# Cross-attention and experts: float32r splits for queries and output projection, and new orders at both ends

## The edit

Wq and Wo are split by GpSimd into a high half rounded to float32r and the remainder (`wH`, `wL`), in the first two iterations. The transposed normalised input (from batch 2 on) and the transposed attention output (all batches) are written by ScalarE as a float32r high half, and VectorE subtracts it from PSUM to get the low half (`x_low`, `norm_low`). The two products then have three float32r passes each instead of one float32 product. At the start, VectorE's `ln1_apply(1)` goes behind the first maxima of batch 0, the second maxima follow it, and the clearing of the expert bias operands on GpSimd goes from the first iteration to the third. At the end, the routing of the last two batches, the second phase's scatter and its block table come a few blocks sooner.

```diff
...
 xT = sb("xT", [P, KC, T])
+xH = sb("xH", [P, KC, T], F32R)
+xL = sb("xL", [P, KC, T], F32R)
+wH = sb("wH", [P, 2, KC, D], F32R)
+wL = sb("wL", [P, 2, KC, D], F32R)
 qH = sb("qH", [P, 3, KC, T], F32R)
...
 on = sb("on", [P, TH, D])
-oT = sb("oT", [P, KC, T])
+oH = sb("oH", [P, KC, T], F32R)
+oL = sb("oL", [P, KC, T], F32R)
 st2 = sb("st2", [P, TH, 6])
...
 NCONST = 12
-NLATE = 15
+NLATE = 12
...
     sp.wait_ge(s("d_ebs"), 16)
-    sp.wait_ge(s("c_late"), NLATE)
+    sp.wait_ge(s("c_ebp"), 2 + E // 2)
     for n in range(2):
...
         pool.iota(xr[:, :, C_ID].bitcast(I32), pattern=[[P, NT]], base=0, channel_multiplier=1).then_inc(n, 1)
-        pool.memset(oner[:, :].bitcast(F32), 0.0).then_inc(n, 1)
-        pool.memset(ebp[:, :, :].bitcast(F32), 0.0).then_inc(n, 1)
-        pool.wait_ge(n, NLATE - 3)
-        pool.memset(oner[0:2, :].bitcast(F32), 1.0).then_inc(n, 1)
+        pool.wait_ge(n, NLATE - 2)
         pool.affine_select(out=utri[:, :], in_=utri[:, :], compare_op=ALU.is_gt, fill=0.0,
...
                            base=0, pattern=[[1, E], [-1, E]], channel_multiplier=0).then_inc(n, 1)
+
+    def bias_operands():
+        n = s("c_ebp")
+        pool.memset(oner[:, :].bitcast(F32), 0.0).then_inc(n, 1)
+        for e in range(0, E, 2):
+            pool.memset(ebp[:, e:e + 2, :].bitcast(F32), 0.0).then_inc(n, 1)
+        pool.wait_ge(n, 1)
+        pool.memset(oner[0:2, :].bitcast(F32), 1.0).then_inc(n, 1)
...
+    def split_weights(n, w):
+        pool.wait_ge(s(f"d_w{w}"), 16)
+        pool.tensor_copy(wH[:, n, :, :], w_nat[:, w, :, :]).then_inc(s("g_wH"), 1)
+        pool.wait_ge(s("g_wH"), n + 1)
+        pool.tensor_tensor(wL[:, n, :, :], w_nat[:, w, :, :], wH[:, n, :, :].bitcast(F32),
+                           ALU.subtract).then_inc(s("g_wL"), 1)
+
     rsqrt1(0)
...
         if i == -1:
+            split_weights(0, 0)
             output_bias()
+        if i == 0:
+            split_weights(1, 3)
+        if i == 1:
+            bias_operands()
         if 0 <= C < B:
...
     rsqrt2(B - 1)
-    for j in range(1, 6):
+    for j in range(1, 4):
         store_block(j)
     scatter(B - 2)
-    for j in range(6, 9):
-        store_block(j)
+    store_block(4)
     scatter(B - 1)
-    for j in range(9, NB):
+    for j in range(5, NB):
         store_block(j)
...
+        if b >= 2:
+            pe.wait_ge(s("v_xL"), b - 1)
+            pe.wait_ge(s("g_wL"), 1)
         for m in range(KC):
-            t = full(PJk[:, m, :], lambda k: w_nat[:, 0, k, m * P:(m + 1) * P], lambda k: xT[:, k, :])
+            cols = slice(m * P, (m + 1) * P)
+            if b < 2:
+                t = full(PJk[:, m, :], lambda k: w_nat[:, 0, k, cols], lambda k: xT[:, k, :])
+            else:
+                t = three(PJk[:, m, :], [lambda k: wH[:, 0, k, cols], lambda k: wL[:, 0, k, cols]],
+                          [lambda k: xH[:, k, :], lambda k: xL[:, k, :]])
         t.then_inc(s("p_q"), 1)
...
     def c_project(b):
-        pe.wait_ge(s("a_oT"), b + 1)
+        pe.wait_ge(s("v_oL"), b + 1)
         if b == 0:
-            pe.wait_ge(s("d_w3"), 16)
+            pe.wait_ge(s("g_wL"), 2)
             pe.wait_ge(s("c_late"), NLATE)
...
             pe.matmul(PJk[:, h, :], onesb[:, :], bo3[:, :], start=True, stop=False)
+            half = slice(h * P, (h + 1) * P)
             for k in range(KC):
-                t = pe.matmul(PJk[:, h, :], oT[:, k, h * P:(h + 1) * P], w_nat[:, 3, k, :],
-                              start=False, stop=(k == KC - 1))
+                pe.matmul(PJk[:, h, :], oH[:, k, half], wH[:, 1, k, :], start=False, stop=False)
+                pe.matmul(PJk[:, h, :], oH[:, k, half], wL[:, 1, k, :], start=False, stop=False)
+                t = pe.matmul(PJk[:, h, :], oL[:, k, half], wH[:, 1, k, :], start=False, stop=(k == KC - 1))
         t.then_inc(s("p_op"), 1)
...
                 pe.wait_ge(s("d_ebp"), 32)
-                pe.wait_ge(s("c_late"), NLATE)
+                pe.wait_ge(s("c_ebp"), 2 + E // 2)
                 pe.wait_ge(s("d_e"), 16 * KC)
...
                     a_keys(A)
+                    mx(M, 1)
             if f == 1:
...
                 if i == -1:
-                    mx(M, 1)
-                    a_values(A)
+                    turn_max(M)
             if f == 5:
...
                     a_queries(A)
+                if i == -1:
+                    a_values(A)
             if f == 6:
...
                     c_project(C)
-                if isM:
+                if isM and i >= 0:
                     read("v_slot", R - 1)
...
     c_project(B - 1)
+    c_hidden_turn(B - 2)
     block_step(3)
-    c_hidden_turn(B - 2)
+    c_logits(B - 2)
     block_step(4)
-    c_logits(B - 2)
     block_step(5)
+    pe.wait_ge(s("a_hT"), B - 1)
+    r_ranks(B - 2)
+    c_hidden_turn(B - 1)
     block_step(6)
-    pe.wait_ge(s("a_hT"), B - 1)
-    c_hidden_turn(B - 1)
-    r_ranks(B - 2)
+    c_logits(B - 1)
     block_step(7)
-    c_logits(B - 1)
     block_step(8)
-    block_step(9)
-    block_step(10)
     r_ranks(B - 1)
-    for j in range(11, NB + 2):
+    for j in range(9, NB + 2):
         block_step(j)
...
             act.wait_ge(s("p_q"), b)
-        act.activation(xT[:, :, :], PJ[:, :], ACT.Copy).then_inc(s("a_xT"), 1)
+        act.activation(xT[:, :, :] if b < 2 else xH[:, :, :], PJ[:, :], ACT.Copy).then_inc(s("a_xT"), 1)
...
             act.wait_ge(s("p_op"), b)
-        act.activation(oT[:, :, :], TR[:, :], ACT.Copy).then_inc(s("a_oT"), 1)
+        act.activation(oH[:, :, :], TR[:, :], ACT.Copy).then_inc(s("a_oT"), 1)
...
                     keys_masked_high(A)
+                    max_copy(M)
                 if A + 1 < B:
...
             if f == 5:
+                if isC:
+                    norm_high(C)
                 if isR:
                     gate_exp(R)
-                if isC:
-                    norm_high(C)
                 if isA:
...
                     out_copy(i, 1)
-                if i == -1:
-                    max_copy(M)
                 if isA:
...
     block_copy(2)
+    hidden_high(B - 2)
     block_copy(3)
-    hidden_high(B - 2)
     block_copy(4)
     hidden(B - 1)
+    gate_exp(B - 2)
     block_copy(5)
-    gate_exp(B - 2)
+    hidden_high(B - 1)
     block_copy(6)
-    hidden_high(B - 1)
     block_copy(7)
-    block_copy(8)
     gate_exp(B - 1)
-    for j in range(9, NB):
+    for j in range(8, NB):
         block_copy(j)
...
         i.then_inc(s("v_qL"), 1)
+
+    def x_low(b):
+        v.wait_ge(s("a_xT"), b + 1)
+        if b >= 3:
+            v.wait_ge(s("p_q"), b)
+        v.tensor_tensor(xL[:, :, :], PJk, xH[:, :, :].bitcast(F32), ALU.subtract).then_inc(s("v_xL"), 1)
+
+    def norm_low(b):
+        v.wait_ge(s("a_oT"), b + 1)
+        if b >= 1:
+            v.wait_ge(s("p_op"), b)
+        v.tensor_tensor(oL[:, :, :], TRk, oH[:, :, :].bitcast(F32), ALU.subtract).then_inc(s("v_oL"), 1)
...
     queries_low(0)
-    ln1_apply(1)
     v.wait_ge(s("d_bv"), 16)
...
                     maxima(M, 0)
+                    ln1_apply(A)
                     keys_low(A)
+                    maxima(M, 1)
                 if 0 <= R - 1:
...
             if f == 4:
-                if i == -1:
-                    maxima(M, 1)
-                    values(A)
                 if A + 1 < B:
                     ln1_stats(A + 1)
+                if isA and A >= 2:
+                    x_low(A)
             if f == 5:
...
                     ln1_apply(A + 1)
+                if isC:
+                    norm_low(C)
                 if isA:
                     queries_low(A)
+                if i == -1:
+                    values(A)
             if f == 6:
...
     hidden_offset(B - 2)
-    block_step(0)
-    block_step(1)
+    norm_low(B - 1)
     block_step(2)
...
     block_step(3)
-    block_step(4)
     hidden_offset(B - 1)
     route_logits(B - 2)
+    route_choice(B - 2)
+    block_step(4)
     block_step(5)
-    route_choice(B - 2)
+    slots(B - 2)
     block_step(6)
-    slots(B - 2)
+    route_logits(B - 1)
+    route_choice(B - 1)
     block_step(7)
-    route_logits(B - 1)
     block_step(8)
-    route_choice(B - 1)
+    slots(B - 1)
+    block_rows(1)
     block_step(9)
     block_step(10)
-    slots(B - 1)
-    block_rows(1)
-    block_step(11)
-    block_step(12)
     block_experts(1)
-    for j in range(13, NB + 2):
+    for j in range(11, NB + 2):
         block_step(j)
...
```

More of the change, by code:

```diff
@@ L175, in xattn_moe_kernel @@
         for n in ("d_w0 d_w1 d_w2 d_w3 d_e d_bqk d_mk d_bv d_bias d_z0 d_z1 d_c0 d_c1 d_sc0 d_sc1 d_ebs d_ebp "
-                  "c_pool c_late c_warm c_dve a_T a_mk a_kbH a_kbL "
-                  "g_r1 g_r2 p_xT p_q p_k p_v p_st p_pv p_mx p_T p_ot p_on p_op p_hT p_lg "
+                  "c_pool c_late c_ebp c_warm c_dve a_T a_mk a_kbH a_kbL "
+                  "g_r1 g_r2 g_wH g_wL v_xL v_oL p_xT p_q p_k p_v p_st p_pv p_mx p_T p_ot p_on p_op p_hT p_lg "
```

## The computation

```python
q = (layernorm(x) @ Wq.T + bq); k = ctx @ Wk.T + bk; v = ctx @ Wv.T + bv
scores = q_h @ k_h.T / sqrt(16)              # per head, -inf where masked
x = x + (softmax(scores) @ v) @ Wo.T + bo
hs = layernorm(x)
probs = softmax(hs @ router_w + router_b)
e = argmax(probs); gate = probs[e]
x = x + gate * (hs @ expert_w[e] + expert_b[e])
```

## Where the time went without the edit

| | us | share of the span |
|---|---|---|
| profiled execution | 224.7 | |
| its span | 222.8 | 100% |
| TensorE matmul busy | 194.8 | 87% |
| TensorE weight load busy (overlaps the matmuls) | 135.7 | 61% |
| VectorE busy | 136.1 | 61% |
| ScalarE busy | 110.5 | 50% |
| GpSimd busy | 69.4 | 31% |

### Its profile

One profiled execution on the slowest core, in us unless ns is written; L12 is line 12 of the kernel. 1 busy time (PEld: TensorE's weight loads), 2 busy tenths in 40 slices (PEclk: granted clock), 3 DMA queues, 4 the chain that ended last, 5 costly groups with the idle time before them and its releaser, 6 DMA issues.

```text
span 222.8 us, 4949 instructions
## 1 busy us (share of the span) xinstructions
PE 194.8 (87%) x1652; PEld 135.7 (61%) x1652; DVE 136.1 (61%) x471; ACT 110.5 (50%) x243; POOL 69.4 (31%) x103
## 2 busy tenths in 40 slices
PE   6969896999999999999999899889699595997760
PEld 2646564666676766757767556556588483875540
DVE  4588765768668877885973874984656373223230
ACT  2546775674775676586487456276234211113100
POOL 6260810010110230131040040040436574675472
PEclk9999999999999999999999999999999969799997
DMA  6899900190000020020020020024874813887110
GB/s 218 292 358 357 308 3 3 52 333 2 0 3 0 4 96 3 0 99 0 3 96 0 3 82 16 0 97 145 249 297 134 262 53 118 263 251 241 40 39 0
DMA packets 15161, 25.18 MB, mean 113 GB/s; under 512 B 2686, under 2 KB 7069, under 8 KB 15136
## 3 DMA queue, kind: packets, MB, share of 16 engines
q1 hardware_dynamic: 11698, 16.65, 23.6%
q0 software_dynamic: 2720, 6.32, 7.6%
q10 hardware_dynamic: 720, 1.91, 2.5%
HBM read 14.33 MB, written 12.37 MB: 120 GB/s over the span
## 4 chain that ended last, share of the span: by engine, by line
PE 71%; DVE 12%; ACT 5%; issue 4%; DMA 2%; POOL 1%; another core or an unknown queue 1%; POOLq 0%; SPq 0%; ACTq 0%; DVEq 0%
PE ps L419 13%; PE ps L598 12%; PE ps L529 6%; PE ps L489 6%; DVE nm L1040 6%; PE ps L485 5%; PE ps L413 5%; PE ps L582 5%; PE ps L459 5%; PE ps L500 4%; PE ps L463 3%; ACT pr L724 2%; PE ps L596 2%; DMA ctxs<-in_ctx_dram 2%; PE ps L513 1%
## 5 line engine op out<-in xcount | busy, mean ns | idle before, releaser
L724 ACT ACTIVATE pr<-ps 120x512 f32<-120x512 f32 x64 | 33.1, 602 | 18.5 <-PE ps L489 18.5
L1040 DVE TENSOR_REDUCE nm<-ps 128x4 bf16<-128x480 f32 x64 | 37.5, 647 | 5.0 <-PE ps L463 5.0
L362 POOL DMA_INDIRECT out_dram<-ob,hb x30 | 29.5, 985 | 20.2 <-DVE ob L1073 12.0
L598 PE MATMUL ps<-ew,bT 128*128 x120 | 33.0, 400 | 0.0
L1073 DVE SCALAR_TENSOR_TENSOR ob<-ps,hb 128x256 f32<-128x256 f32 x30 | 14.2, 481 | 28.6 <-PE ps L598 20.5
L717 ACT ACTIVATE bT<-ps 128x256 f32<-128x256 f32 x30 | 10.9, 381 | 40.0 <-PE ps L582 27.7
L348 POOL TENSOR_TENSOR rs<-ve,mhalf 128x2 f32<-128x2 f32 x8 | 5.7, 708 | 75.1 <-DVE ve L922 75.1
L598 PEld LDWEIGHTS ps<-ew,bT 128*128 128x128 f32 x120 | 22.1, 203 | 1.9
L324 POOL TENSOR_TENSOR rs<-ve,mhalf 128x2 f32<-128x2 f32 x8 | 5.6, 706 | 45.0 <-DVE ve L922 42.0
L357 POOL DMA_INDIRECT rows_by_expert<-xr,slot x16 | 16.0, 1001 | 7.4 <-DVE slot L1007 4.1
L500 PE MATMUL ps<-pr,va 120*32 120x256 f32 x256 | 17.5, 386 | 0.7 <-ACT pr L724 0.5
(11 more groups left out here) (139 smaller groups left out, 359.6 us busy)
## 6 DMA issues: line engine op xcount, KB each, us to landing
hb<-rows_by_expert SPq DMA_DIRECT2D x30, 257.0 KB
rows_by_expert<-zer SPq DMA_DIRECT2D x2, 2056.0 KB, 11.9
xr<-in_x_dram SPq DMA_DIRECT2D x8, 256.0 KB, 4.3
ew<-in_expert_w_dram SPq DMA_DIRECT2D x2, 1024.0 KB, 9.0
ctxs<-in_ctx_dram ACTq DMA_DIRECT2D x1, 840.0 KB, 4.7
out_dram<-ob,hb POOLq DMA_INDIRECT x30
w_nat<-in_Wk_dram ACTq DMA_DIRECT2D x1, 256.0 KB, 3.4
w_nat<-in_Wq_dram ACTq DMA_DIRECT2D x1, 256.0 KB, 4.3
```

What stands on the lines that cost most here:

```text
L362: pool.indirect_dma_start(out_rows, bass.IndirectOffsetOnAxis(ap=hb[:, j % HR, C_ID:C_ID + 1].bitcast(U32), axis=0), ob[:, j % HR, :], Non ...
L598: t = pe.matmul(prod, bT[:, m % 3, k, :], ew[:, k, bass.ds(e, 1), :], start=False, stop=(k == KC - 1))
L724: act.activation(pr[:, r, :, :], SC[r][0:S, :], ACT.Exp, scale=SCALE).then_inc(s("a_exp"), 1)
L1040: v.tensor_reduce(nm[:, b % 2, h, :, 2 * r:2 * r + 2], SC[r][:, 0:G * S].rearrange("p (c e s) -> p c e s", c=KC, e=2), AX_X, ALU.max, nega ...
```

## Timing with the edit

The kernel now needs 2.3% more time.

The changed kernel takes 229.53 us (median of 10 runs, 228.90 to 233.74) against 224.46 us for the kernel before beside it: a ratio of 1.0231, with a 95% interval of 1.0189 to 1.0273. It is slower by about 5 us. The profiled execution took 229.49 us. From its page: the span, the busy time of each engine, and TensorE's granted clock in 40 slices (tenths of full speed; 9 is 90% or more).

The account below looks back on a forecast made before the run. The prediction took the batch loop to be bound by a chain through TensorE and VectorE. From 224.3 us it took 1 (loop), 2 (start) and 1.5 (end), giving 219.8 us, between 214.5 and 223.5.

Parts of the forecast that it names:

- The start: Ahead of the first maxima: batch 1's normalisations (1.84 us) leave the chain, second maxima and their turn come forward; 2 us gained.
- The loop: Over the batches: shorter TensorE stages mostly wait for VectorE, so 0.1 to 0.2 us an iteration, 1 us in all.
- 0.5 us for each query stage: TensorE in the loop: twelve float32r products take about 1.45 us instead of 1.97 for eight float32 products.
- The feared rival: VectorE's 14 new subtractions, 9.4 us, stand in the chain and eat all gains: 227 us; slower by over 1%: chance 0.08.
- The end: Second phase's ranks and scatter come two blocks sooner and block work is packed closer; 1.5 us gained.
- a hole of 2.45 us: At 185.89 us, near the end: may be filled in part, or may be a stall that only moves.

## Afterwards

### Why the prediction was wrong

It said 219.8 us, between 214.5 and 223.5; the kernel took 229.53 us, against 224.46 us for the kernel before beside it. A mark below is the start of ScalarE's copy of a batch's turned (transposed) score maxima, after which that batch's scores may start. A ratio is that to the kernel before.

1. **The start was the step that failed.** The prediction took 1.84 us of normalisations out of the chain ahead of the first maxima, let the second maxima and their turn come forward, and counted 2 us gained. The turn did come forward: the first batch's mark stands at 19.90 us instead of 21.67. But the prediction ended its reading there. The same edit put the values of batch 1 on VectorE behind the statistics, the normalisation and the low queries of the next batches, and TensorE's keys of batch 2, which stand ahead of the first scores in TensorE's order, write to the bank of PSUM (the matmul results' memory) that these values leave. They waited 1.92 us for it. The first scores started at 25.56 us instead of 22.29, and the second batch's mark came 3.29 us later than before. **The late values of batch 1 are the main cause of the 5 us.** With only these values put back to where they had been relative to that normalisation, the ratio fell from 1.0231 to 1.0041 (interval 1.0002 to 1.0079), so 4.3 us came back. With the new orders but plain float32 products, the ratio was 1.0166 (1.0044 to 1.0288), so a loss does not need the new arithmetic; that run can't say how much of it. Nor were the counted 2 us there once the values were back. The edit also put TensorE's queries of batch 1 (1.99 us) behind the turn, where they had stood ahead of it. With the values put back and the weight splits moved forward, the first mark came 1.91 us sooner than before, but the first scores started at 22.37 us (22.29 before), and the second mark stood at 37.63 us (37.54 before). That the queries alone eat the gain is read from these traces; no run put them back.

2. **The clock had a part in the profile, which is not shown to follow from the edit.** TensorE was busy 10.46 us of the 15 between 15 and 30 us, against 14.04 before. Later, from 42 to 46 us, it was busy throughout at a granted clock of 0.61, mostly the 1.2 GHz level, and from the second mark to the third the lag grew from 3.29 to 5.00 us. The prediction had no term for that. The Trainium skill, "TensorE: Matmul & The Clock Gate", section "Part 1: The HAM clock gate", says that an idle spell puts TensorE's clock down to half; the traces agree only in part. The low stretch comes behind idling (2.16 us busy in the 4 us ahead), but the kernel before was busy 2.13 of 4 us at the same point of its work and kept 1.00. Two kernels with values and splits forward, alike up to the end, were both busy 2.15 of 4 us there; one went on at 0.58 and the other at 1.00. With the weight splits alone moved ahead, the low clock fell on the queries of batch 1 (3.68 us instead of 1.99). Executions with the same mean granted clock, 0.964, show what is left without it: six of the kernel before, beside the later experiments, took 224.94 to 225.64 us, three of the changed kernel 228.84 to 229.41 us. So 3.2 to 4.5 us of the loss stand beside an equal mean clock.

3. **The loop gained a little more than counted, and the splits had a price that was left out.** The prediction counted 0.1 to 0.2 us an iteration, 1 us in all, since a shorter TensorE would wait for VectorE there; from the third mark to the eighth the profile gains 1.51 us, 0.30 an iteration. Its 0.5 us for each query stage on TensorE was too much: from first start to the next instruction's start a stage went from 1.81 to 1.51 us. The feared rival, 14 subtractions of VectorE in the chain, did not come about: 0.69 us of low half fits the gap ahead of the low queries. Yet with float32r alone on the old orders the kernel took 227.08 us, a ratio of 1.0066 (1.0030 to 1.0103): slower. The splits of the weights themselves cost at the start, a term that the prediction left out. GpSimd's split of Wq ran beside VectorE's normalisation, which took 2.31 us instead of 0.83, and TensorE waited 2.15 us for the low keys behind it, 0.70 before. The Trainium skill, "SBUF — State Buffer", section "SBUF: two separate sides", says that VectorE and GpSimd share a port pair which one of them holds alone; the trace agrees, as the normalisation takes 0.82 us again as soon as the split is elsewhere. In the changed kernel the split is worth about 0.6 of the 1.92 us that the keys waited, an estimate: its low queries started 3.53 us behind TensorE's queries (23.32 and 19.79 us), and 2.91 us (22.56 and 19.65 us) with values and splits moved forward.

4. **The end gave nothing.** The prediction counted 1.5 us, and said that a hole of 2.45 us there might only move. By the traces it did: TensorE's wait behind ScalarE's copy went from 2.65 to 2.19 us and comes 5.1 us later. Behind the eighth mark the changed kernel's profile takes 1.31 us more, and TensorE's waits ahead of the blocks' bias matmuls went from 6.9 to 8.1 us. Of these, 2.16 us are waits for blocks that VectorE finishes behind the routing chain, which did not occur before. The timed runs do not bear out a cost: with values and splits moved forward the ratio was 1.0042 with the new end and 1.0066 with the old, and the intervals overlap. So the step failed as a gain; whether it is a loss stays open.

Open, too, is the last half per cent. With values and splits moved forward and the old end, the profile is 1.2 us shorter than the kernel before's (221.6 against 222.8 us of span), but the timed ratio is 1.0066. That profile is of the fastest of seven executions (223.51 us, with a median of 225.89), so it does not stand for the others, and one profile per kernel, with stretches of low clock in differing places, can't tell what those spent.

### What to carry to other kernels

When an edit moves work forward on an engine, look for what it moved back on the same engine, and follow that to its readers: here a 0.41 us addition decided when the first scores could start, through a bank that another engine wanted to reuse. Judge a start by the time of the first full step of the loop, not by the first wait that goes away: here the first mark came 1.77 us sooner and the second 3.29 us later. And price the preparation of an arithmetic trick (splits, low halves) where it runs, beside which instruction of which engine, before pricing the passes that it saves.

### What the runs showed of the hardware

From first start to the next instruction's start, twelve float32r passes of 256 columns took 1.51 us on TensorE and eight float32 passes 1.81 us. A VectorE normalisation of 256 columns in float32, two at a time, took 0.73 to 0.83 us in most places, 2.03 to 2.31 us beside a GpSimd cast and subtraction of 512 columns, and 1.92 us beside a GpSimd memset of 2048 columns. The low clock nearly doubled what it met (3.68 us for queries of 1.99), and fell in differing places: at 42 to 46 us in the changed kernel's profile, at 18 to 22 us with the splits moved, and in three profiles nowhere before the blocks at the end. Two programs alike up to the end ran the same stretch at 0.58 and at 1.00. One profile had a slow start (first keys 2.04 instead of 1.12 us) in which the granted clock read 1.00.
